# Releasing a projection block before its last stores have landed, and turning the first row maxima at an earlier scan

### Which function is being tuned?

```python
def layer0(x, latents, attention_mask):          # x: context 8 x 1601 x 256, latents 8 x 256 x 256
    h = concatenate([x, latents], axis=1)
    q = latents @ q_w + q_b
    kv = h @ kv_w + kv_b                          # keys and values of 1857 rows, 16 heads of 16
    attn = softmax(where(mask, einsum('bkhd,bnhd->bhkn', q, kmat) / DH, -inf))
    out = rmsnorm(einsum('bhkn,bnhd->bkhd', attn, v) @ out_w + out_b + latents, postnorm_w)
    return gelu(out @ mlp_w1 + mlp_b1) @ mlp_w2 + mlp_b2 + latents

def layer1(hidden_state, context, mask):         # 32 heads of 8 in 8 groups
    q, k, v = hidden_state @ Wq + bq, context @ Wk + bk, context @ Wv + bv
    attn = softmax(q k^T / sqrt(8) + mask)
    return layernorm((attn v) @ Wo + bo + hidden_state) * gamma + beta
```

### Which lines change?

The flag's product and copy, which stood at the end of the projections, stand at their start, and the flag and bias rows are stored in batch 1. The stores are counted in groups; SyncE's end of the projections waits for layer 0's keys and queries alone, and SyncE and ScalarE wait for the others (layer 1's keys, and the values of both layers) inside attention. The value buffers and layer 1's key pieces lie first in SBUF, under probs and out_T of layer 0's attention. The constant rows of slot 3 are set by GpSimd, behind its constants, instead of VectorE, in both layers. The first group's maxima are turned behind scan pair NS + 4 instead of LEAD - 2.

```diff
@@ -82,17 +82,19 @@
         self.NI, self.NV, self.PB, self.STEPS = len(self.items), len(self.values), 4, 4
-        self.STORES = 2 * HALVES + 1 if rest else 2 * HALVES + 2
-        self.POOL_STORES = 0 if rest else len(RUNS) * G0 + 2
+        self.STORES = 2 * HALVES + 1 if rest else 2 * HALVES
+        self.Q_STORES, self.K1_STORES, self.V_STORES = len(RUNS) * G0, 2, 2
         self.WEIGHTS = 4 if rest else 12
         self.psum = tiles.enter_context(nc.psum_tensor(("rest_" if rest else "proj_") + "psum", [P, 8, 512], F32))
+        self.vals = [sb(f"vals{i}", [P, self.nkb, VW], F32) for i in range(2)]
+        if not rest:
+            pc_k1 = [sb(f"pc_k1_{i}", [P, 3, 2, C1], BF16) for i in range(2)]
         self.w = {"k0": sb("w_k0", [P, HALVES, H], F32)}
...
         self.pc = {"k0": [sb(f"pc_k0_{i}", [P, HALVES, 3, self.n0], BF16) for i in range(2)]}
-        self.vals = [sb(f"vals{i}", [P, self.nkb, VW], F32) for i in range(2)]
         self.xf = sb("xf", [P, 4, 512], F32)
@@ -119,7 +121,9 @@
         if not rest:
-            self.pool_stored = [sem(f"pool_stored{i}") for i in range(2)]
+            self.q_stored = [sem(f"q_stored{i}") for i in range(2)]
+            self.k1_stored = [sem(f"k1_stored{i}") for i in range(2)]
+            self.v_stored = [sem(f"v_stored{i}") for i in range(2)]
             self.bias_done, self.qbias, self.bias_stored = sem("bias_done"), sem("qbias"), sem("bias_stored")
@@ -138,15 +142,22 @@
-    def stores_done(self, eng, i, batches):
+    def early_stored(self, eng, i, batches):
...
         if not self.rest:
-            eng.wait_ge(self.pool_stored[i], 16 * self.POOL_STORES * batches)
+            eng.wait_ge(self.q_stored[i], 16 * self.Q_STORES * batches)
+    def late_stored(self, eng, i, batches):
+        if not self.rest:
+            eng.wait_ge(self.k1_stored[i], 16 * self.K1_STORES * batches)
+            eng.wait_ge(self.v_stored[i], 16 * self.V_STORES * batches)
...
         for i in range(2):
-            self.stores_done(eng, i, B // 2)
+            self.early_stored(eng, i, B // 2)
+            self.late_stored(eng, i, B // 2)
@@ -187,18 +198,19 @@
                     dst = scratch["kp1"][b].rearrange("g c (i h k) -> h g c i k", h=2, k=C1)[half]
-                    sp.dma_start(dst, self.pc["k1"][b % 2][64 * half:64 * half + 64]).then_inc(self.stored[b % 2], 16)
+                    sp.dma_start(dst, self.pc["k1"][b % 2][64 * half:64 * half + 64]).then_inc(self.k1_stored[b % 2], 16)
             if b + 2 < B:
                 load(b + 2)
-            if not self.rest and b == 0:
+            if not self.rest and b == 1:
                 sp.wait_ge(self.bias_done, 5)
                 sp.dma_start(scratch["bias1"], self.bias1[:]).then_inc(self.bias_stored, 16)
+                sp.wait_ge(self.flag_done, 1)
+                sp.dma_start(scratch["flag0"], self.flag[:]).then_inc(self.bias_stored, 16)
         if not self.rest:
-            sp.wait_ge(self.flag_done, 1)
-            sp.dma_start(scratch["flag0"], self.flag[:]).then_inc(self.bias_stored, 16)
             sp.wait_ge(self.bias_stored, 48)
-        self.all_stored(sp)
+        for i in range(2):
+            self.early_stored(sp, i, B // 2)
@@ -216,15 +228,17 @@
                     pool.dma_start(dst[:, c:c + n, :], self.pc["q0"][b % 2][lo:lo + 64, G // 2, pc:pc + 1, :].to_broadcast([64, n, SQ]))\
-                        .then_inc(self.pool_stored[b % 2], 16)
+                        .then_inc(self.q_stored[b % 2], 16)
             pool.wait_ge(self.val_read, (b + 1) * self.NV)
-            pool.dma_start(scratch["v0"][b, :, SKIP0:, :], self.vals[b % 2][:, SKIP0:, 0:H]).then_inc(self.pool_stored[b % 2], 16)
-            pool.dma_start(scratch["v1"][b], self.vals[b % 2][:, 0:NKB1, H:VW]).then_inc(self.pool_stored[b % 2], 16)
+            pool.dma_start(scratch["v0"][b, :, SKIP0:, :], self.vals[b % 2][:, SKIP0:, 0:H]).then_inc(self.v_stored[b % 2], 16)
+            pool.dma_start(scratch["v1"][b], self.vals[b % 2][:, 0:NKB1, H:VW]).then_inc(self.v_stored[b % 2], 16)
...
             pe.wait_ge(self.pads_zero, 2)
+            pe.wait_ge(self.flag_rows, 2)
+            nc.tensor.matmul(self.psum[0:1, 2 * self.PB - 1, 0:1], self.any_row[:], self.ones[:], start=True, stop=True).then_inc(self.flag_sum, 1)
@@ -247,6 +261,8 @@
                 pe.wait_ge(self.val_read, count - self.PB + 1)
+            if count == self.PB - 1 and not self.rest:
+                pe.wait_ge(self.flag_done, 1)
             at = 0
@@ -262,10 +278,6 @@
                     values(b, n)
-        if not self.rest:
-            pe.wait_ge(self.flag_rows, 2)
-            pe.wait_ge(self.item_read, 2 * B * self.NI)
-            nc.tensor.matmul(self.psum[0:1, 0, 0:1], self.any_row[:], self.ones[:], start=True, stop=True).then_inc(self.flag_sum, 1)
@@ -297,6 +310,8 @@
                               accum_out=self.any_row[:]).then_inc(self.flag_rows, 1)
+            dve.wait_ge(self.flag_sum, 1)
+            dve.tensor_copy(self.flag[:], self.psum[0:1, 2 * self.PB - 1, 0:1]).then_inc(self.flag_done, 1)
@@ -328,14 +344,11 @@
                     split(b, n)
-        if not self.rest:
-            dve.wait_ge(self.flag_sum, 1)
-            dve.tensor_copy(self.flag[:], self.psum[0:1, 0, 0:1]).then_inc(self.flag_done, 1)
...
-def project_inputs(nc, t, scratch):
-    with ExitStack() as ctx:
-        proj = Projection(nc, ctx, ctx, False)
...
+def project_inputs(nc, ctx, t, scratch):
+    with ExitStack() as tiles:
+        proj = Projection(nc, ctx, tiles, False)
         with nc.Block() as block:
@@ -356,6 +369,7 @@
                 proj.vector(dve)
+    return proj
@@ -577,11 +591,12 @@
+        probs_ring = sb("probs", [P, max(2 * NPROB, 2 * fast.NKB), 512], F32)
+        out_T = sb("out_T", [P, 2, SQ], F32)
         keys = [sb(f"keys{i}", [P, KH, KEYS], BF16) for i in range(SLOTS)]
...
         values = [sb(f"values{i}", [P, NKB, KH, 32], F32) for i in range(2)]
-        probs_ring = sb("probs", [P, max(2 * NPROB, 2 * fast.NKB), 512], F32)
         probs = probs_ring[:, 0:2 * NPROB].rearrange("p (u a) n -> p u (a n)", a=2)
@@ -638,6 +652,12 @@
+        def inputs_stored(eng):
+            if proj:
+                for i in range(2):
+                    proj.late_stored(eng, i, B // 2)
@@ -767,6 +787,7 @@
                 load(0, 1)
+                inputs_stored(sp)
                 load_values(0, 0)
@@ -895,6 +917,8 @@
+                fast_rows(pool, 3)
@@ -1115,7 +1140,7 @@
                     pair(0, n)
-                    if n == fast.LEAD - 2:
+                    if n == fast.NS + 4:
                         pe.wait_ge(constants, FAST_CONSTS)
@@ -1216,6 +1242,7 @@
                 maxima_rows(0, 0)
+                inputs_stored(act)
@@ -1335,8 +1363,7 @@
-                for n in (1, 3):
-                    fast_rows(dve, n)
+                fast_rows(dve, 1)
                 for n in range(fast.LEAD):
@@ -1922,10 +1950,11 @@
     }
-    project_inputs(nc, t, scratch)
-    with nc.sbuf_tensor("attn_T", [P, HALVES, B, SQ], F32) as attn_T:
+    with ExitStack() as sems, ExitStack() as tiles:
+        proj = project_inputs(nc, sems, t, scratch)
+        attn_T = tiles.enter_context(nc.sbuf_tensor("attn_T", [P, HALVES, B, SQ], F32))
         scratch["attn_T"] = attn_T
-        attention(nc, t, scratch, 0)
+        attention(nc, t, scratch, 0, proj)
         middle(nc, t, scratch)
```

More of the change, by code:

```diff
@@ L102, in __init__ @@
             self.pc["q0"] = [sb(f"pc_q0_{i}", [P, HALVES, 3, SQ], BF16) for i in range(2)]
-            self.pc["k1"] = [sb(f"pc_k1_{i}", [P, 3, 2, C1], BF16) for i in range(2)]
+            self.pc["k1"] = pc_k1
             self.mask_i = sb("mask_i", [B, SC], I32)
@@ L279, in scalar @@
                 if b >= 2 and n == 0:
-                    self.stores_done(act, b % 2, b // 2)
+                    self.early_stored(act, b % 2, b // 2)
+                    self.late_stored(act, b % 2, b // 2)
                 if count >= 4:
@@ L319, in values @@
             if b >= 2 and n == 0:
-                self.stores_done(dve, b % 2, b // 2)
+                self.early_stored(dve, b % 2, b // 2)
+                self.late_stored(dve, b % 2, b // 2)
             dve.tensor_tensor(self.vals[b % 2][:, kb:kb + kbs, c:c + cols],
@@ L540, in choose, with attention @@
         short()
-def attention(nc, t, scratch, layer):
+def attention(nc, t, scratch, layer, proj=None):
     L0 = layer == 0
@@ L594, in attention @@
         ident_b = sb("ident_b", [P, P], BF16)
-        out_T = sb("out_T", [P, 2, SQ], F32)
         if not L0:
@@ L936, in general_program @@
                 if L0:
+                    inputs_stored(pool)
                     rest.all_stored(pool)
@@ L1147, in general_program @@
                 if L0:
+                    inputs_stored(pe)
                     rest.tensor(nc, pe)
@@ L1353, in general_program @@
                 if L0:
+                    inputs_stored(dve)
                     rest.vector(dve)
```

### What did one profiled run look like?

The page is one execution under the profiler, slowest core; times in us unless marked ns, Lnnn a source line. Parts: engine busy times, 40 slices in busy tenths (PEclk is TensorE's granted clock), DMA queues, the critical chain, the costliest instruction groups (busy, mean ns, idle before and its releaser), DMA issues. The chain is left out here.

```text
span 1909.6 us, 39288 instructions
## 1 busy us (share of the span) xinstructions
PE 1651.5 (86%) x14756; PEld 732.9 (38%) x14756; DVE 1451.2 (76%) x1774; ACT 1259.2 (66%) x1856; POOL 245.4 (13%) x598
## 2 busy tenths in 40 slices
PE   6998599999957987279999999999999999999975
PEld 5666144444424655013333333333333333333324
DVE  4776566676626654289999999999999999999928
ACT  2343167666624652038888888888888888888870
POOL 2444211111132000100000000000000000000004
PEclk9999599999978999559999999999999999999997
DMA  5998445554442221312222222222222222222103
GB/s 162 274 295 234 102 109 113 113 112 104 90 150 69 86 81 41 97 33 41 41 41 41 41 39 41 40 43 40 42 41 40 40 42 38 43 39 41 30 18 95
DMA packets 231844, 151.88 MB, mean 80 GB/s; under 512 B 159749, under 2 KB 205317, under 8 KB 231638
## 3 DMA queue, kind: packets, MB, share of 16 engines
q1 hardware_dynamic: 225366, 133.21, 29.3%
q0 software_dynamic: 6272, 16.00, 2.7%
HBM read 106.21 MB, written 38.70 MB: 76 GB/s over the span
## 5 line engine op out<-in xcount | busy, mean ns | idle before, releaser
L1205 ACT ACTIVATE a_probs<-a_psum 128x1024 f32<-128x1024 f32 (+2 forms) x1376 | 1050.3, 806 | 216.7 <-PE a_psum L1099 105.1
L1322 DVE TENSOR_REDUCE a_m_two<-a_psum 128x1 f32<-128x1024 f32 (+1 forms) x768 | 825.3, 1109 | 169.7 <-PE a_psum L1061 161.9
L1111 PE MATMUL a_psum<-a_probs,a_values 128*32 128x256 f32 (+1 forms) x8192 | 558.2, 387 | 0.1
L1061 PE MATMUL a_psum<-a_keys,a_queries 48*128 48x512 bf16 (+2 forms) x2560 | 445.5, 339 | 103.3 <-DVE a_m_two L1322 36.6
L1099 PE MATMUL a_psum<-a_queries,a_keys 50*128 50x512 bf16 (+1 forms) x1664 | 418.9, 387 | 38.3 <-ACT a_probs L1205 34.1
L1326 DVE TENSOR_REDUCE a_m_two<-a_psum 128x2 f32<-128x1024 f32 (+1 forms) x320 | 350.6, 1112 | 7.0 <-PE a_psum L1061 4.1
L1111 PEld LDWEIGHTS a_psum<-a_probs,a_values 128*32 128x32 f32 (+1 forms) x8192 | 211.1, 109 | 235.2 <-issue 145.4
L1061 PEld LDWEIGHTS a_psum<-a_keys,a_queries 48*128 48x128 bf16 (+1 forms) x2560 | 128.1, 96 | 336.6 <-DVE a_m_two L1322 137.8
L1099 PEld LDWEIGHTS a_psum<-a_queries,a_keys 50*128 50x128 bf16 (+1 forms) x1664 | 108.7, 94 | 290.5 <-ACT a_probs L1205 214.1
L1095 PE MATMUL a_psum<-a_queries,a_keys 99*128 99x256 bf16 x768 | 125.5, 276 | 15.4 <-DMA a_queries<-mrows 8.1
L886 POOL COPY a_values<-a_values_in 128x104 f32<-128x104 f32 (+1 forms) x96 | 33.5, 349 | 810.8 <-PE a_psum L1111 782.9
(11 more groups left out here) (123 smaller groups left out, 930.5 us busy)
## 6 DMA issues: line engine op xcount, KB each, us to landing
a_keys<-kp SPq DMA_DIRECT2D x768, 26.0 KB
proj_hT<-in_ctxT SPq DMA_DIRECT2D x16, 800.5 KB, 9.1
mid_mask<-in_mask SPq DMA_DIRECT2D x16, 800.5 KB, 4.4
kp<-proj_pc_k SPq DMA_DIRECT2D x32, 288.0 KB, 4.2
a_keys<-kp SPq DMA_DIRECT2D x32, 288.0 KB
v<-proj_vals POOLq DMA_DIRECT2D x8, 768.0 KB, 4.9
a_keys<-kp SPq DMA_DIRECT2D x32, 192.0 KB
a_queries<-qp SPq DMA_DIRECT2D x32, 192.0 KB
```

The source lines that it names most:

```text
L1061: mm = nc.tensor.matmul(max_psum[:, n % 2, i, at:at + keys_n], queries[slot][r0:r1, j, qb * P:(qb + 1) * P], keys[slot][r0:r1, j % KH, k0: ...
L1111: mm = nc.tensor.matmul(out_psum[32 * j:32 * j + 32, :], values[G % 2][0:rows, fast.FIRST // P + kb, j % KH, :], probs_ring[0:rows, 2 * kb ...
L1205: nc.scalar.activation(probs_ring[0:rows, halves[0]:halves[-1] + 1, :], buf[0:rows, 0:len(halves), :], ACT.Exp).then_inc(probs_ready, 1)
L1322: ins = dve.tensor_reduce(m_two[:, G % 2, jq, at:at + 1], buf, AX.XY, ALU.max)
```

### What were the times without the change?

| | |
|---|---|
| median of 3 runs | 1904.55 us (1897.84 to 1906.52) |
| the profiled execution's own time | 1911.32 us |
| its span | 1909.6 us |
| TensorE busy | 1651.5 us, 86% of the span |
| VectorE busy | 1451.2 us, 76% |
| ScalarE busy | 1259.2 us, 66% |
| GpSimd busy | 245.4 us, 13% |
| mean granted clock of TensorE | 0.946 of full speed |

### What happened to the run time?

New time over old: 0.9964, so close to no change.

| | before | after |
|---|---|---|
| median of 6 runs | 1904.32 us (1897.84 to 1906.52) | 1896.14 us (1894.7 to 1899.05) |
| the profiled execution's own time | 1911.32 us | 1895.25 us |
| its span | 1909.6 us | 1893.3 us |
| mean granted clock of TensorE | 0.946 | 0.952 |

The ratio is 0.9964, 95% interval [0.9947, 0.9981]: 6.9 us faster (0.0036 of 1904.32), somewhere between 3.6 and 10.1 us. The two profiled spans lie 16.3 us apart, twice as far as the medians, so this pair of traces also holds differences that are not the change's. The table behind the experiments tells them apart.

The account below looks back on a forecast made before the run. The chip was taken to wait at a block boundary where the change acts, with all terms in series: 4 + 1.9 + 1.8 + 1.3 = 9.0 us, from 1904.55 to 1895.5 us, range 1888 to 1902 us.

Parts of the forecast that it names:

- The early release: At the block boundary, SyncE no longer waits for stores to land: release at about 190 instead of 195, credited 4 us.
- The 1 us taken off for stores in flight: At the boundary, flag read and branch share the DMA engines with stores in flight, so 4 us of 5 credited.
- The memset off VectorE: Slot 3's memset moves to GpSimd, which has room; scans start 1.9 us sooner, the first pair being ready after 0.68 us.
- The turn in layer 0: Layer 0's turned maxima leave after pair 12 instead of 14, so the fills waiting for them start 1.8 us sooner.
- The turn in layer 1: Turn four scans sooner, but the fill stands behind TensorE's last scan pair; only its 1.29 us wait vanishes, counted as 1.3.
- The way to the slower side: Stores in flight delay flag reads, branch and first key loads by more than all terms give: about 1910 us; slower 0.05.

### Why the prediction came out as it did

The forecast was 1895.5 us (1888 to 1902), made of four terms: 4 us from the early release of the block, 1.9 from the memset taken off VectorE, 1.8 and 1.3 from the early turn in the two layers, 9.0 in all. Measured were 1896.14 us, by the ratio 6.9 us faster than before. That the total lies so near is in part luck: the first term brought nothing, the last was worth about three times its size, and the two errors nearly cancelled.

**The main cause of the gain is the scan side of the change**: setting slot 3's rows on GpSimd and turning the first maxima earlier. Alone, these took the kernel from 1902.65 to 1898.93 us (ratio 0.9976 [0.9958, 0.9993]), while the changed waits of the block's end alone left it where it was (1905.03 against 1902.65, ratio 1.0009 [0.9991, 1.0026]). With the turn alone the ratio was already 0.9978 [0.996, 0.9996], so what the memset adds shows in the profiles but not in the times.

**The early release, put at 4 us, gave nothing.** This is the step that failed: "I put the release at about 190 instead of about 195". SyncE did come to the block's end at 190.1 us instead of 196.2, but every engine has to come there, and GpSimd stood in a drain from 186.8 until 196.5. It had issued the last two value stores, and its drain ended 1.8 us behind the landing of the second at 194.8. Two waits of nearly equal length held the block before, until 196.0 each, and the change took away one; the release moved from 196.3 to 196.7. With the last two value stores issued by SyncE in the changed kernel, the block was released 3.7 us behind VectorE's last work in it instead of 9.0, TensorE idled 17.78 us instead of 22.80, and the kernel took 1892.51 us (ratio to before 0.9936 [0.9911, 0.9962], against 0.9964 [0.9947, 0.9981] for the change as it was; the intervals overlap, so the 5 us are read at the boundary of one profile, and their size in the total is not shown). With the same move in the kernel before, where SyncE still waits, the ratio was 0.9984 [0.9967, 1.0001]. If anything the release cost a little: TensorE's first scan comes 22.8 us after its last value product in the changed kernel (208.44 - 185.64) and 22.3 before (207.92 - 185.60).

**The 1 us taken off for stores in flight** (4 us credited of 5) was too much: with the block released early and stores still under way, it took 12.0 us from the release to the first scan, against 11.4 to 11.8 in six profiles with none in flight.

**The memset off VectorE, put at 1.9 us, gave 1.7 us**: fills start 14.78 us behind the first scan with it and 16.51 without it. VectorE's first scan came 0.88 us behind TensorE's start, where the term had 0.68. GpSimd had the room.

**The turn in layer 0, put at 1.8 us, gave 1.8 us** at the fills (18.37 to 16.51). Together the two terms moved ScalarE's first read-out of a group by 3.2 us with the block's end as before (32.24 to 29.06) and by 3.5 with the changed one (30.61 to 27.12), against 3.7 forecast.

**The turn in layer 1, put at 1.3 us, was mis-sized: it gave about 4.3.** The wait of 1.29 us ahead of the fills did vanish. But TensorE runs at a granted clock of 0.50 there, behind 30 us of idle time at the boundary between blocks, and with the gap ahead of the fills closed the clock rose to 1.00 about 34 us behind the first scan in all four profiles, instead of 38 to 44 in the three with the gap. The clock is worth having: in the kernel before, a batch of 16 value products in layer 0 took 1.79 us at 0.50 and 1.07 at 1.00. The read-out of the first group came 2.2 to 5.3 us sooner, 4.3 in the means, of which 3.7 were left at the kernel's end. The forecast took its terms from waits alone. The Trainium skill, "TensorE: Matmul & The Clock Gate", section "What's actually happening", says that the clock follows how busy TensorE has been recently and has the two states of 1.2 and 2.4 GHz; the rows agree, with 0.50 and 1.00 and the earlier rise where the gap is closed. That the gap is what moves the rise is argued from four profiles against three, not isolated by a run that changes the clock alone, and with the same TensorE work the rise still scattered by 6 us among the three.

For the scan side the stretches of the profiles add up to about 7 us (3.2 to 3.5 in layer 0, 3.7 in layer 1), within the interval of the scan side alone (1.3 to 8.0 us) and that of the whole change (3.6 to 10.1 us). The rest of the 16.3 us between the two spans first compared does not follow the scan side: in layer 0 the changed block's end went with a further 1.6 to 1.9 us up to the read-out, for which no run here names a cause, and alone that changed end gained nothing in the times; the middle part (output projection, MLP, layer 1's queries) took 247.29 us before and 242.95 after, but also 247.42 with the scan side alone and 243.38 with the turn alone, and the layer 0 stretch between the first read-out and the start of the middle part ranged from 304.1 to 307.2 over seven profiles, without regard to the change.

The way to the slower side, stores in flight that delay the branch, did not come: the boundary lost at most 0.5 us in the changed kernel.

### What carries over to other kernels?

Before a wait at a block's end is shortened, list when every engine reaches that end, its closing drain included, and not only the engine whose wait is named: here removing one of two equal waits gave nothing, and removing both took 5 us off TensorE's idle time at the boundary. Stores that are to outlive a block are not to be issued by an engine whose drain waits for them. And where TensorE is at half clock in a start-up stretch, a gap closed ahead of dense work may be worth more than its own length: here a wait of 1.3 us went and 4.3 us were gained at the read-out, though the link through the clock is argued and not isolated.

### What did the runs show of the hardware?

- GpSimd's drain at the end of a block followed the DMAs that GpSimd itself had issued: in all seven profiles it ended 1.1 to 1.8 us behind the landing of the last of them. It was 9.1 to 9.8 us long in the five kernels whose last value stores GpSimd issued. With these stores issued by SyncE it was over at 179.7 and 182.0, behind query stores that landed at 178.0 and 180.9, and did not wait for SyncE's stores, which landed until 189.5 and 192.3. ScalarE's drain took 1.1 us and VectorE's 0.6 in every run.
- A changeover between blocks with a flag read and a branch costs far more than the meeting of the engines, which were released within 0.3 us of the last arrival: 1.3 us from release to GpSimd's first memset, 5.8 to 6.7 to VectorE's, and 11.4 to 12.0 to TensorE's first product, which also waits for the key loads behind the memsets.
- TensorE's granted clock can rise at different places behind the same work: in layer 1 it left 0.50 between 850 and 852 us in one kernel and between 840 and 842 in another, 42.8 and 37.6 us behind the first scan, though both ran the same TensorE instructions until then, at distances from that scan that differ by less than 0.1 us up to the fills.
- The middle part falls on two levels, 242.3 to 243.4 us in three profiles and 247.0 to 247.5 in four, for the same instructions. No run here explains it. The step between them is more than half of the gain that was to be measured, so single profiles of this kernel can't be compared by their spans.
